# Reordered steps in run 0, a sigmoid on ScalarE, decay and projections at other points, and a factor load in halves

## The chip, the cores and the metric

One Trainium2 chip, a program on all 8 of its cores. Each core computes 2 of 16 sequences with the same instructions; nothing is exchanged between cores. The metric is the device time of the slowest core in microseconds. Before the change it is 295.28 us (median of 3 runs, 295.25 to 295.62).

## What is computed

Six residual steps on x of shape (16, 256, 128), each core with B = 2 sequences n of T = 256 positions, C = 128 channels:

```
x = x + 0.5 * ffn(ln(x))
x = x + mixer(ln(x))             # recurrence, then softmax attention on its output, 16 heads of 8
x = x + 0.5 * ffn(ln(x))
x = x + 0.5 * moe(ln(x))
x = x + gla(ln(x))               # gated linear attention, 16 heads of 8
x = x + 0.5 * moe(ln(x))
```

The two that matter here:

```
gla:  gk = log_sigmoid(x @ Wg1 @ Wg2 + bg2) / 16
      S = exp(gk_t) * S + k_t v_t^T ;  o_t = (S . q_t) * 8**-0.5
      o = o * rsqrt(mean(o*o) + eps) * g_norm ;  g = x @ Wg
      out = (o * (g * sigmoid(g))) @ Wo
moe:  gates = sigmoid(x @ w_gate); one expert of 8 is chosen for each of 8 heads (argmax)
      values = gate * (x @ value_expert) ;  out = softmax(causal(q k^T)) @ values
      sum over heads of gate * (out @ output_expert)
```

## The kernel before

**Stages.** There are four MoE runs r = 0 to 3 (`moe_tensor`, `moe_scalar`, `moe_vector`, `moe_sync`). Runs 0 and 1 are the first MoE step for sequences 0 and 1, runs 2 and 3 the last one. Other stages are woven into each run ("beside"): run 0 has the end of the mixer and the last FFN (`ffn_*`, j = 3) of sequence 1; run 1 has the GLA of sequence 0, run 2 the GLA of sequence 1, run 3 nothing. In its output phase each run also takes in the front of the next run ("following", `moe_front_*`: norm, gate logits, queries, keys, the choice of expert).

**How the order is set.** Each engine's program is written in order, one generator for each stage. A stage yields a point ahead of each of its steps, from a table by engine (`GLA_AT`, `END_AT`, `FFN_AT`, `FRONT_AT`). The run calls `beside.until(point)` at its own points, and all steps whose number is not above that point are then issued. The points of a run are: 0 the start; 1 to 8 behind heads 0 to 7 of the first loop (score rows, largest value, exponentials, one product with an expert and one predicated copy each); 9 to 16 behind heads 0 to 7 of the second loop (probabilities turned, the other eight expert products and copies); 17 behind the weighing; 18 to 33 behind the output groups g = 0 to 15. Run 0 has 100 added to its points. The two `following` and `beside` streams are asked in the order beside, following.

**The output phase.** For g = 0 and 2 VectorE multiplies one bank of weighed values by factors (L1318; half b = 0 or 1). For each g it makes a pick (L1326: mask times values, one of three buffers) and TensorE multiplies it by two output experts into one bank (L1170, eight matmuls). VectorE may be two groups ahead. The last instruction adds the bank to x (L1331), which is also what the next run's GLA statistics wait for.

**The factors.** Once all exponentials of a run are done, VectorE computes 1/sum times the gate (L1309, L1310), TensorE turns it, ScalarE copies it, and SyncE writes it to DRAM (L1261) and reads it back, broadcast over partitions, with two DMAs (L1266). `COEFS_AT` is the head in the second loop at which this is done. One semaphore counts both DMAs; VectorE waits for it ahead of both L1318.

**The recurrence of GLA.** TensorE: low-rank gate input, queries and keys (L1376 to L1378), the gate's second product (L1381) and the values (L427). ScalarE: relu and abs of the gate (L1435, L1436), high part of the values (L437), keys and queries (L1439, L1440), log and exp of the decay. VectorE: low part of the values (`value_low`, L444), then four chunks; in each, TensorE spreads two value rows, VectorE multiplies them by the keys (L465, twice) and scans (L476, twice). GpSimd multiplies four states at a time by the queries (`query_states`, L485), TensorE sums (L495). For the output gate ScalarE copies the gate and its exponential (L1447, L1448), GpSimd adds 1 (L1473), VectorE takes the reciprocal (L1502).

**Waits** are semaphores; an engine stands at a wait with all that is behind it in its own program.

## Time and profile before

| | before |
|---|---|
| time, median of 3 runs | 295.28 us |
| profiled execution | 296.38 us |
| its span on the slowest core (core 1) | 294.6 us |
| spans of the 8 cores | 290.0 to 294.6 us |
| busy on core 1: TensorE, VectorE, ScalarE, GpSimd | 262.6, 213.0, 124.7, 56.9 us |
| share of the chain that ended last: TensorE, VectorE, issue | 51%, 27%, 7% |
| add to x (L1331) at the end of run 0 and of run 3, core 1 | 141.85, 291.88 us |

The profile is one execution, taken by the hardware on every core; lists below are of the core named. In a list in order of time a line has start, duration, engine (PE TensorE, PEld its weight load, DVE VectorE, ACT ScalarE, POOL GpSimd, SP SyncE), line of the kernel, operation, output and inputs, shapes and a count of merged instructions. In brackets stands how long the engine was idle just before, and what ended that idle time. A window line has the busy time of each engine in that stretch and the granted TensorE clock as a share of 2.4 GHz. The rows themselves stand in the section on rows.

### The profile page before, as it was taken

What the parts mean: (1) busy time and instruction counts of PE and PEld (TensorE: products, weight loads), DVE (VectorE), ACT (ScalarE), POOL (GpSimd) and SP (SyncE); (2) the same over time, 40 slices, a digit from 0 to 9 for tenths busy, and PEclk for the clock granted to TensorE, in tenths of its full rate; (3) what the DMA queues carried; (4) which work ended last, traced back from release to release, by engine and by line L of the source; (5) the groups of instructions that cost most, each with busy time, mean ns of one, the idle gap of its engine ahead of it and who ended that gap; (6) DMA issues with size and microseconds to landing.
All of it is one profiled execution on the core that took longest, in us unless ns stands there. A gap on an engine that the chain in (4) does not pass through costs nothing.

```text
span 294.6 us, 5158 instructions; the slowest of 8 cores (290.0 to 294.6 us)
## 1 busy us (share of the span) xinstructions
PE 262.6 (89%) x1933; PEld 198.7 (67%) x1933; DVE 213.0 (72%) x532; ACT 124.7 (42%) x356; POOL 56.9 (19%) x57
## 2 busy tenths in 40 slices
...
GB/s 170 321 334 174 0 2 0 3 0 2 0 4 200 88 75 0 2 0 2 22 238 33 72 2 2 0 0 129 164 5 72 0 0 2 23 163 140 57 2 18
DMA packets 7433, 18.57 MB, mean 63 GB/s; under 512 B 944, under 2 KB 4464, under 8 KB 7152
## 3 DMA queue, kind: packets, MB, share of 16 engines
...
q14 instruction: 10, 0.08, 0.1%
...
## 4 chain that ended last, share of the span: by engine, by line
PE 51%; DVE 27%; issue 7%; POOL 6%; ACT 5%; DMA 3%; POOLq 0%; SPq 0%; DVEq 0%; ACTq 0%
PE bank L1170 14%; DVE all_states L476 5%; PE bank L191 4%; PE bank L1117 4%; PE bank L809 3%; DVE mixer_vaug L1281 3%; PE bank L1119 3%; PE bank L1118 3%; DVE all_turned_place L1326 2%; PE bank L793 2%; DVE all_norm L183 2%; POOL all_rstd L174 2%; PE bank L1102 2%; PE bank L1100 2%; POOL all_prod L485 2%
## 5 line engine op out<-in xcount | busy, mean ns | idle before, releaser
L1281 DVE COPY_PREDICATED mixer_vaug<-moe_onehot,bank 128x512 f32<-128x512 uint32 x64 | 45.1, 728 | 15.9 <-PE bank L1119 15.7
L1170 PE MATMUL bank<-all_pack_moe_o,all_turned_place 128*128 128x128 f32 x352 | 46.8, 283 | 4.3 <-DVE all_turned_place L1326 4.0
L1170 PEld LDWEIGHTS bank<-all_pack_moe_o,all_turned_place 128*128 128x128 f32 x352 | 43.4, 197 | 6.3 <-issue 3.5
L191 PE MATMUL bank<-all_clock_rows 128*128 128x256 bf16 x275 | 38.5, 288 | 1.1 <-POOL all_clock_rows L239 1.1
L1326 DVE TENSOR_TENSOR all_turned_place<-moe_masks,mixer_probs 128x512 f32<-128x512 bf16 x44 | 30.7, 716 | 12.1 <-PE bank L1170 11.9
L1117 PE MATMUL bank<-all_experts_high,moe_n_high 128*128 128x512 f32 x64 | 30.7, 480 | 4.2 <-DVE mixer_vaug L1281 4.1
L191 PEld LDWEIGHTS bank<-all_clock_rows 128*128 128x128 bf16 x275 | 26.8, 103 | 9.6 <-issue 2.9
L1214 ACT ACTIVATE mixer_probs<-mixer_probs,moe_minus_max 128x128 f32<-128x128 f32 x64 | 28.3, 444 | 5.9 <-DVE moe_minus_max L1293 5.8
L476 DVE TENSOR_TENSOR_SCAN all_states<-all_decay,all_states 128x256 f32<-128x256 f32 x32 | 27.5, 899 | 0.0
L1223 ACT ACTIVATE all_turned_place<-bank,moe_top_gate 128x256 f32<-128x256 f32 x64 | 23.2, 418 | 10.0 <-PE bank L1143 9.8
L174 POOL TENSOR_TENSOR all_rstd<-all_var_eps,all_minus_half 128x2 f32<-128x2 f32 x12 | 8.8, 731 | 90.9 <-DVE all_var_eps L169 90.7
L1119 PE MATMUL bank<-all_experts_high,moe_n_low 128*128 128x512 f32 x64 | 25.5, 398 | 0.0
L1118 PE MATMUL bank<-all_low_moe_v,moe_n_high 128*128 128x512 f32 x64 | 25.2, 394 | 0.0
L1170 PE MATMUL bank<-all_pack_moe_o,moe_picked 128*128 128x128 f32 x160 | 22.5, 286 | 1.7 <-DVE moe_picked L1326 1.4
L1170 PEld LDWEIGHTS bank<-all_pack_moe_o,moe_picked 128*128 128x128 f32 x160 | 20.3, 199 | 2.6 <-DVE moe_picked L1326 2.6
L1117 PEld LDWEIGHTS bank<-all_experts_high,moe_n_high 128*128 128x128 f32 x64 | 12.0, 188 | 13.2 <-DVE mixer_vaug L1281 9.9
L485 POOL TENSOR_TENSOR all_prod<-all_states,all_qT 128x1024 f32<-128x1024 f32 x6 | 14.2, 2373 | 30.3 <-DVE all_states L476 30.3
L1293 DVE CUSTOM_DVE_ANT_0 mixer_probs<-bank,all_pack_moe_masks 128x128 f32<-128x128 f32 x64 | 19.0, 355 | 1.0 <-PE bank L1102 0.6
L1326 DVE TENSOR_TENSOR moe_picked<-moe_masks,mixer_probs 128x512 f32<-128x512 bf16 x20 | 15.0, 751 | 2.3 <-PE bank L1170 1.6
L1143 PE MATMUL bank<-all_pack_ffn,mixer_probs 128*128 128x128 f32 x96 | 16.2, 278 | 0.2
L1143 PEld LDWEIGHTS bank<-all_pack_ffn,mixer_probs 128*128 128x128 f32 x96 | 11.4, 140 | 5.7 <-ACT all_turned_place L1223 2.7
L1119 PEld LDWEIGHTS bank<-all_experts_high,moe_n_low 128*128 128x128 f32 x64 | 12.1, 189 | 2.8
...
## 6 DMA issues: line engine op xcount, KB each, us to landing
...
```

What stands on the lines that cost most here:

```text
L191: pe.matmul(k.bank[bank][:, T:2 * T], k.clock_rows[:, 0:P], k.clock_rows[:], start=fresh, stop=True, skip_group_check=True)
L476: dve.tensor_tensor_scan(s.M[:, e, :], s.decay[:, n, :], s.kv[:, e, :], 0.0, ALU.mult, ALU.add).then_inc(s.scan_done, 1)
L485: eng.tensor_tensor(s.prod[:, e, :], s.M[:, e, :], s.qT[:, n, :].unsqueeze(1).broadcast_to([P, D // 2, T]), ALU.mult).then_inc(s.prod_read ...
L1117: pe.matmul(out, high, k.experts_high[:, e, :], start=True, stop=False)
L1118: pe.matmul(out, high, k.experts_low[:, e, :], start=False, stop=False)
L1119: pe.matmul(out, low, k.experts_high[:, e, :], start=False, stop=True).then_inc(s.experts_ready, 1)
L1143: ins = pe.transpose(s_banks[h % 2][:, b * P:(b + 1) * P], s.probs[:, h, b * P:(b + 1) * P], w["ident"])
L1170: ins = pe.matmul(acc[:, t * C:(t + 1) * C], s.picked[g % 3][:, j, t * P:(t + 1) * P], w["moe_o"][:, p, e + j, :], start=(g == 0 and j == ...
L1214: ins = act.activation(s.probs[:, h, at], s.probs[:, h, at], ACT.Exp, scale=-1.0, bias=s.minus_max[:, h, t:t + 1], accum_out=s.sums[:, t * ...
L1223: ins = act.activation(s.probsT[:, h, at], s_banks[h % 2][:, at], ACT.Copy, scale=s.top_gate[:, t * EH + h:t * EH + h + 1])
L1281: dve.copy_predicated(s.values[:, t, :, :], s.onehot[:, t, :, e:e + 1].bitcast(U32).broadcast_to([P, EH, EK]), e_banks[j % 2][:, :].rearra ...
L1326: dve.tensor_tensor(s.picked[g % 3], s.masks[:, p, e:e + 2, :], s.oT[:, p, :].unsqueeze(1).broadcast_to([P, 2, T]), ALU.mult).then_inc(s.p ...
```

## The change

- **Points.** In run 0 the end of the mixer (`END_AT`) and the last FFN (`FFN_AT`) come one step earlier for most steps. The next run's front (`FRONT_AT`) comes one group later on TensorE and, for the norm and the gates, on VectorE. GLA's steps (`GLA_AT`) are at other points on all engines: norm, projections and values earlier, chunks at 7, 8, 10 and 12 instead of 8, 10, 12 and 13, the add to x at 25 instead of 24. Half points are new: the loop of heads asks `beside.until` once more ahead of each pair.
- **GLA on ScalarE.** Keys and queries are copied ahead of the decay's relu and abs, with a semaphore of their own. The sigmoid of the output gate becomes Exp, Ln (with 1 added) and Exp on ScalarE; GpSimd's addition and VectorE's reciprocal go.
- **Recurrence.** Two multiplies of 128x256 by the keys become one of 128x512 (GLA alone, which has no bias).
- **Factors.** `COEFS_AT` is 1 instead of 2 in runs 1 and 2. The factors are loaded with four DMAs, two for each half, and a semaphore for each half.

```diff
-GLA_AT = {"tensor": (3, 5, 6, 7, 8, 9, 11, 12, 14, 17, 18, 22, 23), "scalar": (3, 3, 5, 6, 6, 7, 12, 20, 20, 27, 30),
-          "pool": (2, 8, 13, 13, 14, 14, 14), "vector": (0, 1, 6, 8, 10, 12, 13, 16, 20, 22, 24)}
+GLA_AT = {"tensor": (2.5, 4, 4.5, 6.5, 7, 8, 10, 11, 13, 16, 17, 22, 23), "scalar": (2, 3, 4, 4, 4, 5, 17, 17, 20, 20, 27),
+          "pool": (0, 4, 12, 12, 17, 17, 21), "vector": (0, 0.5, 4.5, 7, 8, 10, 12, 20, 22, 25)}
-END_AT = {"tensor": (115, 116, 117), "scalar": (116,), "vector": (115, 118)}
-FFN_AT = {"tensor": (120, 121), "scalar": (120,), "pool": (118, 119), "vector": (118, 119, 124)}
-FRONT_AT = {"tensor": (25, 26, 26, 27), "scalar": (31, 32, 32, 32), "pool": (20, 20), "vector": (25, 25, 30, 32, 33)}
+END_AT = {"tensor": (114, 115, 116), "scalar": (115,), "vector": (114, 116)}
+FFN_AT = {"tensor": (119, 120), "scalar": (119,), "pool": (116, 118), "vector": (116, 118, 123)}
+FRONT_AT = {"tensor": (26, 27, 27, 28), "scalar": (31, 32, 32, 32), "pool": (25, 25), "vector": (25, 26, 31, 32, 33)}
...
-    for e in (2 * chunk, 2 * chunk + 1):
-        v = v_bank[:, (e % 2) * T:(e % 2 + 1) * T]
-        if v_bias is None:
-            ins = dve.tensor_tensor(s.kv[:, e, :], v, s.kT[:, n, :], ALU.mult)
...
+    if v_bias is None:
+        dve.tensor_tensor(s.kv[:, 2 * chunk:2 * chunk + 2, :], v_bank[:, :].rearrange("p (e t) -> p e t", t=T),
+                          s.kT[:, n, :].unsqueeze(1).broadcast_to([P, 2, T]), ALU.mult).then_inc(s.kv_done, 2)
...
-COEFS_AT = (2, 2, 2, 1)
+COEFS_AT = (2, 1, 1, 1)
...
+        beside.until(AT_HEAD + 2 * p - 0.5)      
...
-    for j in range(2):
-        sp.dma_start(s.coefs[EK * j:EK * (j + 1)],
-                     s.coefs_out.rearrange("(p j) t -> j p t", j=2)[j].unsqueeze(0).broadcast_to([EK, PAIRS, T])
-                     ).then_inc(s.coefs_loaded, 16)
+    for b in range(2):
+        for j in range(2):
+            sp.dma_start(s.coefs[EK * j:EK * (j + 1), 2 * b:2 * b + 2],
+                         s.coefs_out.rearrange("(p j) t -> j p t", j=2)[j, 2 * b:2 * b + 2].unsqueeze(0).broadcast_to([EK, 2, T])
+                         ).then_inc(s.coefs_loaded[b], 16)
...
-            dve.wait_ge(s.coefs_loaded, 32 * (r + 1))
+            dve.wait_ge(s.coefs_loaded[b], 32 * (r + 1))
...
     yield at[2]
+    act.wait_ge(s.qk_psum, n + 1)
+    act.activation(s.kT[:, n, :], v[:, T:2 * T], ACT.Copy)
+    act.activation(s.qT[:, n, :], v[:, 0:T], ACT.Copy).then_inc(s.qkT_ready, 1)
+    yield at[3]
     act.wait_ge(s.qkz_ready, n + 1)
...
-    act.activation(s.gate[:], x[:, 0:TILES * C], ACT.Copy)
-    act.activation(s.gate_exp[:], x[:, 0:TILES * C], ACT.Exp, scale=-1.0).then_inc(s.gate_exp_ready, 1)
+    chain.link(act.activation(s.gate_exp[:], x[:, 0:TILES * C], ACT.Exp, scale=-1.0))
+    act.activation(s.gate[:], x[:, 0:TILES * C], ACT.Copy).then_inc(s.gate_exp_ready, 1)
+    chain.link(act.activation(s.gate_exp[:], s.gate_exp[:], ACT.Ln, bias=1.0))
+    act.activation(s.gate_exp[:], s.gate_exp[:], ACT.Exp, scale=-1.0).then_inc(s.sigmoid_ready, 1)
...
-    pool.tensor_scalar(s.gate_exp[:], s.gate_exp[:], 1.0, None, ALU.add).then_inc(s.one_added, 1)
...
-    dve.wait_ge(s.one_added, n + 1)
-    dve.reciprocal(s.gate_exp[:], s.gate_exp[:]).then_inc(s.sigmoid_ready, 1)
```

## Rows read from the trace of the kernel before

**Rows 1.** The cores: span, mean granted TensorE clock.

```profile
core 0: 290.0 us, clock 0.994
core 1: 294.6 us, clock 0.983
```

**Rows 2.** SyncE in order of time, mask write of run 0, cores 0, 1, 5.

```profile
84.88 0.53 SPq L1249 DMA_DIRECT2D masks_out<-moe_masksT  x1
...
85.76 0.53 SPq L1249 DMA_DIRECT2D masks_out<-moe_masksT  x1
...
86.46 0.53 SPq L1249 DMA_DIRECT2D masks_out<-moe_masksT  x1
```

**Rows 3.** VectorE in order of time, end of run 0, cores 0 and 1.

```profile
138.11 0.42 DVE L1331 SCALAR_TENSOR_TENSOR all_x<-bank,all_x 128x256 f32<-128x256 f32 x1 [0.78 <-PE bank L1170]
...
141.85 0.42 DVE L1331 SCALAR_TENSOR_TENSOR all_x<-bank,all_x 128x256 f32<-128x256 f32 x1 [0.79 <-PE bank L1170]
```

**Rows 4.** Windows, core 0: us, busy PE, PEld, DVE, ACT, POOL, clock, DMA.

```profile
115.00:120.00 5.00, 2.40 (x19) 2.02 (x18) 4.28 (x12) 0.00 (x0) 1.78 (x2) 1.00 0.00 0
120.00:125.00 5.00, 5.00 (x47) 5.00 (x47) 3.99 (x11) 0.38 (x1) 0.08 (x1) 1.00 0.01 3
```

**Rows 5.** The same windows on core 1.

```profile
115.00:120.00 5.00, 2.92 (x25) 2.38 (x20) 3.83 (x12) 0.00 (x0) 1.78 (x2) 0.97 0.00 0
120.00:125.00 5.00, 4.48 (x21) 4.49 (x22) 2.60 (x5) 0.38 (x1) 0.00 (x0) 0.50 0.02 3
```

**Rows 6.** In order of time, core 1, first factor multiply of run 3.

```profile
275.67 0.69 DVE L1318 TENSOR_TENSOR mixer_probs<-bank,moe_coefs 128x512 f32<-128x512 f32 x1 [2.03 <-DMA moe_coefs<-coefs_out]
```

**Rows 7.** In order of time, core 0, output phase of run 0: VectorE, then TensorE.

```profile
113.14 0.69 DVE L1318 TENSOR_TENSOR mixer_probs<-bank,moe_coefs 128x512 f32<-128x512 f32 x1 [1.26 <-PE bank L1156]
115.00 0.42 DVE L910 TENSOR_TENSOR all_x<-all_x,bank 128x256 f32<-128x256 f32 x1 [0.44 <-PE bank L886]
116.27 0.17 DVE L169 TENSOR_SCALAR all_var_eps<-all_mean_var 128x2 f32<-128x2 f32 x1
...
114.81 1.06 PE L1170 MATMUL bank<-all_pack_moe_o,all_turned_place 128*128 128x128 f32 x8
117.08 1.16 PE L1170 MATMUL bank<-all_pack_moe_o,all_turned_place 128*128 128x128 f32 x8 [1.22 <-DVE all_turned_place L1326]
119.62 1.16 PE L1170 MATMUL bank<-all_pack_moe_o,moe_picked 128*128 128x128 f32 x8 [1.38 <-DVE moe_picked L1326]
126.41 0.41 PE L198 MATMUL bank<-all_pack_ffn,all_norm 128*128 128x128 f32 x2 [0.50 <-DVE all_norm L183]
137.01 1.06 PE L1170 MATMUL bank<-all_pack_moe_o,all_turned_place 128*128 128x128 f32 x8
```

**Rows 8.** In order of time, core 1, run 1, around its output phase.

```profile
169.79 0.73 DVE L1281 COPY_PREDICATED mixer_vaug<-moe_onehot,bank 128x512 f32<-128x512 uint32 x1 [0.42 <-PE bank L1119]
...
171.43 1.75 DVE L1502 RECIPROCAL mixer_qk<-mixer_qk 128x256 f32<-128x256 f32 x1 [0.90 <-POOL mixer_qk L1473]
...
173.10 0.63 DVE L1318 TENSOR_TENSOR mixer_probs<-bank,moe_coefs 128x512 f32<-128x512 f32 x1
...
182.56 0.42 DVE L1514 TENSOR_TENSOR all_x<-all_x,bank 128x256 f32<-128x256 f32 x1 [1.32 <-PE bank L1417]
...
186.05 0.41 PE L198 MATMUL bank<-all_pack_ffn,all_norm 128*128 128x128 f32 x2 [1.26 <-DVE all_norm L183]
```

**Rows 9.** In order of time, core 1, one chunk's multiplies by the keys.

```profile
156.74 0.74 DVE L465 TENSOR_TENSOR all_states<-bank,all_kT 128x256 f32<-128x256 f32 x2
```

**Rows 10.** In order of time, core 1, low part of the values.

```profile
153.65 0.69 DVE L444 TENSOR_TENSOR all_v_parts<-bank,all_v_parts 64x512 fp32r<-64x512 f32 x1 [1.59 <-ACT all_v_parts L437]
```

**Rows 11.** In order of time, core 1: a factor multiply; query product and scan.

```profile
160.07 0.18 DVE L1310 TENSOR_TENSOR moe_coef<-moe_coef,moe_top_gate 128x16 f32<-128x16 f32 x1
...
218.45 2.39 POOL L485 TENSOR_TENSOR all_prod<-all_states,all_qT 128x1024 f32<-128x1024 f32 x1 [5.96 <-DVE all_states L476]
...
219.77 1.62 DVE L476 TENSOR_TENSOR_SCAN all_states<-all_decay,all_states 128x256 f32<-128x256 f32 x1
```

More of the change, by code:

```diff
@@ L461, in outer_and_scan @@
     dve.wait_ge(s.v_ready, of(n, chunk + 1, D // 2))
-    for e in (2 * chunk, 2 * chunk + 1):
-        v = v_bank[:, (e % 2) * T:(e % 2 + 1) * T]
-        if v_bias is None:
-            ins = dve.tensor_tensor(s.kv[:, e, :], v, s.kT[:, n, :], ALU.mult)
-        else:
-            ins = dve.scalar_tensor_tensor(s.kv[:, e, :], v, v_bias[:, e:e + 1], s.kT[:, n, :], ALU.add, ALU.mult)
-        ins.then_inc(s.kv_done, 1)
+    if v_bias is None:
+        dve.tensor_tensor(s.kv[:, 2 * chunk:2 * chunk + 2, :], v_bank[:, :].rearrange("p (e t) -> p e t", t=T),
+                          s.kT[:, n, :].unsqueeze(1).broadcast_to([P, 2, T]), ALU.mult).then_inc(s.kv_done, 2)
+    else:
+        for e in (2 * chunk, 2 * chunk + 1):
+            dve.scalar_tensor_tensor(s.kv[:, e, :], v_bank[:, (e % 2) * T:(e % 2 + 1) * T], v_bias[:, e:e + 1],
+                                     s.kT[:, n, :], ALU.add, ALU.mult).then_inc(s.kv_done, 1)
     if chunk == 0:
@@ L955, in moe_stage @@
      s.o_ready, s.oT_ready, s.picked_ready, s.picked_used, s.x_done, s.low_ready, s.masks_turned, s.masksT_ready,
[L956 removed]
+     s.coefs_turned, s.coefsT_ready, s.masks_stored, s.coefs_stored, s.masks_loaded, *s.coefs_loaded) = s.sems(
         "coef_ready", "nT_ready", "q_psum", "q_ready", "k_psum", "k_ready", "logits_psum", "gate_exp_ready",
@@ L959, in moe_stage @@
         "o_ready", "oT_ready", "picked_ready", "picked_used", "x_done", "low_ready", "masks_turned", "masksT_ready",
-        "coefs_turned", "coefsT_ready", "masks_stored", "coefs_stored", "masks_loaded", "coefs_loaded")
+        "coefs_turned", "coefsT_ready", "masks_stored", "coefs_stored", "masks_loaded", "coefs_loaded", "other_coefs_loaded")
     return s
@@ L1258, in moe_sync @@
     if r:
-        sp.wait_ge(s.coefs_loaded, 32 * r)
+        sp.wait_ge(s.coefs_loaded[0], 32 * r)
+        sp.wait_ge(s.coefs_loaded[1], 32 * r)
     for t in range(TILES):
@@ L1301, in moe_vector @@
         largest(2 * p + 1)
+        beside.until(AT_HEAD + 2 * p - 0.5)
         for h in (2 * p, 2 * p + 1):
@@ L1354, in gla_stage @@
     s.minus_bg = s.sb("minus_bg", [P, 1])
-    (s.low_psum, s.low_ready, s.gate_psum, s.gate_exp_ready, s.gate_ready, s.one_added, s.sigmoid_ready, s.o_sq_ready,
+    (s.low_psum, s.low_ready, s.gate_psum, s.gate_exp_ready, s.gate_ready, s.sigmoid_ready, s.o_sq_ready,
      s.z_ready, s.guess_ready, s.on_ready, s.gated_ready, s.on_turned, s.onT_ready, s.out_ready, s.x_done, s.oT_ready,
-     s.o_rows, s.bg_ready) = s.sems(
-        "low_psum", "low_ready", "gate_psum", "gate_exp_ready", "gate_ready", "one_added", "sigmoid_ready", "o_sq_ready",
+     s.o_rows, s.bg_ready, s.qk_psum) = s.sems(
+        "low_psum", "low_ready", "gate_psum", "gate_exp_ready", "gate_ready", "sigmoid_ready", "o_sq_ready",
         "z_ready", "guess_ready", "on_ready", "gated_ready", "on_turned", "onT_ready", "out_ready", "x_done", "oT_ready",
-        "o_rows", "bg_ready")
+        "o_rows", "bg_ready", "qk_psum")
     return s
@@ L1377, in gla_tensor @@
     pe.matmul(v[:, 0:T], w["gla_q"], s.nT[:, n, :], start=True, stop=True)
-    pe.matmul(v[:, T:2 * T], w["gla_k"], s.nT[:, n, :], start=True, stop=True)
+    pe.matmul(v[:, T:2 * T], w["gla_k"], s.nT[:, n, :], start=True, stop=True).then_inc(s.qk_psum, 1)
     yield at[2]
@@ L1437, in gla_scalar @@
     value_high(act, s, u, n)
-    yield at[3]
-    act.activation(s.kT[:, n, :], v[:, T:2 * T], ACT.Copy)
-    act.activation(s.qT[:, n, :], v[:, 0:T], ACT.Copy).then_inc(s.qkT_ready, 1)
     yield at[4]
@@ L1507, in gla_vector @@
     dve.tensor_scalar(s.ms[:], s.ms[:], 1.0 / D, RMS_EPS, ALU.mult, ALU.add).then_inc(s.z_ready, 1)
-    yield at[9]
+    yield at[8]
     refine_root(dve, chain, s, s.ms, n)
```

4 lines of the change are left out of this document (1 added, 3 removed).

## The prediction

> **What bounds the kernel now.** I read the cores first: no two have the same span, core 0 takes 290.0 us and core 1 takes 294.6 [rows 1]. The time is that of the slowest core, so there are two things to price: what every core does, and what only slow cores lose. Comparing one SyncE issue and one VectorE instruction on both cores places the loss: core 1 is 0.88 us behind at 84.88 [rows 2], and 3.74 us behind at 138.11 [rows 3]. So 2.86 us of its 4.6 are lost between. The windows show why: both cores leave TensorE idle after 115 us (2.40 and 2.92 us busy in 5), and on core 1 alone the granted clock is then 0.50, the 1.2 GHz level, for the next 5 us [rows 4, 5]. A last 0.77 us is lost in the final MoE run, where the factor multiply (L1318) waits 2.03 us for the factor load, against 1.26 in run 0, where only TensorE holds it [rows 6, 7].
>
> For what every core does I read the order of time around the places that the diff moves. In the expert-output stage of run 0, TensorE is the worker (a group of L1170 every 0.89 us), but VectorE is late three times: TensorE idles 1.22, 1.38 and 0.50 us [rows 7]. In runs 1 and 2 the scan and the predicated copies keep VectorE full, a 1.75 us reciprocal stands ahead of the factor multiply, and later the residual add holds VectorE 1.32 us, whereafter TensorE idles 1.26 us before the turn for the next run [rows 8].
>
> **Run 0's order.** Attention's last transposes, its residual add, and the following FFN's norm move one step up. The add, statistics and variance take about 1.44 us from 115.00 [rows 7] and stood between the first two picks (L1326). They now stand ahead of the factor multiply, where VectorE idles 1.26 us, so they cost 0.2. The transposes and the projection (L886, 0.44 us of issue) now stand before the weighing, with the ScalarE copy between them: the last predicated copy comes about 0.55 later. Group 0 starts at 115.4 instead of 114.81. From there the stage before takes 137.90 - 114.81 = 23.1 us, the last group at 137.01 plus 0.89 [rows 7]. Its work is 16 x 0.89 = 14.2, plus about 4.2 for the FFN and the next front, so 4.7 are idle. In the new order the norm is applied behind pick 0, its power being done by then, so group 1 starts about 1.2 after group 0 (before: 2.27), and group 2 about 1.35 later (before: 2.54). The following front applies its norm one group later, so that pick 8 fills VectorE's wait for GpSimd's power and TensorE's 0.50 goes. What stays idle is about 0.3, 0.1 and 0.6 (for the low half of the norm, on GpSimd), and small change: 19.8 us in all. Gain 23.1 - 19.8 - 0.6 = 2.7 us. Bounds: 1.9 (the start 1.4 later, if the copy and the transposes wait for each other) and 3.1.
>
> **Runs 1 and 2, outputs.** The GLA add goes one group later, behind pick 7, which needs nothing but TensorE's group 4. In the old clock of run 1, pick 7 then runs inside the 1.32 us wait, the add at 182.56, statistics to 184.0, pick 8 to 184.7, norm to 185.35, turn at 185.6 (now 186.05), group 9 at 186.05. The wait for GpSimd's low half stays (about 0.6). So the turn is 0.45 earlier, and a group of 0.89 that now comes behind it is already done. Gain 0.45 + 0.89 = 1.35, in each run; bounds 0.8 and 1.5.
>
> **Runs 1 and 2, recurrence.** (a) The sigmoid leaves VectorE (1.75) and GpSimd's add for ScalarE, which has been idle by then; Exp, Copy, Ln, Exp at about 0.42 each are done before the weighing is. The factor multiply may start 1.25 after the last predicated copy: in run 1 that copy ends at 170.52, so 171.8 for 173.10 [rows 8]. Gain 1.3. (b) Two multiplies of 128x256 take 0.74 together [rows 9]; one of 128x512 from PSUM takes 0.63 to 0.69 [rows 7, 8]. 4 x 0.05 = 0.2. (c) Norm, projections and the values come two or three steps up: TensorE's GLA products fill its waits. But ScalarE then does keys, decay logs and the high part ahead of exponentials 4 to 7, and VectorE's value_low stands before predicated copy 4: it waits for the high part, which I put at 151.7 (value_low now starts at 153.65, after a wait of 1.59 [rows 10]). From there I add VectorE's own work, each from its start to the next one's start in the dense stretch from 153.65 to 163.24: value_low 0.72, twelve copies at 0.62, two maxima 1.12, four chunks at 1.80, factors 0.39. That is 16.9, to 168.6, without waits. (d) The factors (L1309, L1310) move ahead by one copy, and with the recurrence's chunks earlier they now stand behind chunk 1 and one copy: in the middle of GpSimd's query product (L485). There the trace speaks against the change. The scan that meets that product takes 1.62 us where one of a free pair takes about 0.66; it ends at 221.39, which is 0.55 after GpSimd's product has ended at 220.84 [rows 11]. It seems to have stood until then. The scan reads two SBUF tensors. L1310 also reads two SBUF tensors. It is issued about 1.0 after the product began, of 2.39: it should stand 1.4 us instead of 0.18 [rows 11]. The scan's own loss (1.0 in run 2, about 0.5 in run 1) goes, since chunk 2 comes later.
>
> This is the rule of the Trainium skill, SBUF — State Buffer, in the part on engine and AXI ports: the port pair that VectorE and GpSimd share is held for a whole instruction, and a VectorE instruction with two SBUF inputs blocks against a GpSimd one that reads SBUF. The scan rows agree [rows 11]; no row here shows it for an instruction as short as L1310.
>
> With 168.6 + 1.4 and the ping-pong of the last two copies with TensorE (about 1.1), the last copy ends at 171.1, 0.6 later than before; the factor multiply starts at 172.35 for 173.10. Gain 0.75 in run 1; in run 2, where the scan lost 0.5 more, 1.2. Bounds for each: -0.5 (ScalarE's new block late by one exponential and L1310 as above) and +2.2 (L1310 not held).
>
> **Factor load in halves.** Four DMAs for two, each of half the bytes. The first half needs two issues as before; I expect it to land at least 0.77 earlier, as then only TensorE holds L1318. Worth 0.77 on core 1, nothing on core 0. The second half is issued behind it and needed two us later. Bounds 0 and 0.77.
>
> **Sum.** For a core without loss: 2.7 + 2 x 1.35 + 0.75 + 1.2 = 7.35. The profiled execution took 296.38 us with a span of 294.6, and is 1.1 above the median of 295.28. From 296.38 go 7.35, 0.77 for the factors, and 2.86 for the clock, as the idle time after 115 us that came before its fall goes from 2.6 to about 0.8. Back come 0.7 (cores that start behind, as core 5 at 86.46 [rows 2], become the slowest) and 1.0, my choice between 0 and 2.86, for a fall elsewhere. That is 286.7. Against the median, which has less of such losses to give back, I take 286.5.
>
> **Rivals.**
> (A) L1310 is not held. For: it is short. Against: the scan rows. 1.2 us more in each run: 284.1. Chance 0.15.
> (B) ScalarE becomes the bound of the recurrence. Its block of some 3 us stands ahead of exponentials 4 to 7, all of which the factors wait for. Runs 1 and 2 then give nothing before their outputs: 286.5 + 1.95 = 288.5, to 290. For: value_low already waits 1.59 for it. Against: it idled later. Chance 0.2.
> (C) The clock still falls on some core in run 0, or in the next front instead: 286.5 + 2.86 = 289.4, to 291. For: TensorE will be only some 3 of 5 us busy between 160 and 170 us, as after 115 before. Against: VectorE is the bound there, so that a fall in that stretch alone is hidden. Chance 0.13.
> (D) Slower than before. TensorE's new gaps behind L1310 bring the 1.2 GHz level not for 5 us but through the weighing, outputs and front of both runs, where TensorE is the bound. One us at that level costs half a us there; from 18 us of it on one core the gain of 9 is eaten. 296.5. Chance 0.03.
> (E) The change does not do what it says: the halves land together with what the whole did. 0.77 stays; inside the forecast's own range.
>
> **How the numbers follow.** Forecast 0.49 (285 to 288.3). The range 283.0 to 290.5 takes in A, B and half of C. A measurement of this kernel can tell 0.2%, 0.6 us, from no change. Below 294.7 lie the forecast, A, B and C, together 0.97, of which I leave 0.02 to no change and 0.01 to slower, as all terms could miss together: faster 0.94, same 0.02, slower 0.04.
>
> **What would show it.** The first two gaps of L1170 in run 0 gone, with the granted clock 1.0 from 120 to 125 us on all cores; L1318 in run 1 some 30.0 us after the run's first statistics (before: 30.8); L1310 at about 1.4 us in runs 1 and 2 and 0.18 in 0 and 3; no DMA ahead of the last run's L1318. Wrong would be: exponential 7 ending after 157.5 in run 1's old clock (B), or a window at 0.50 in a front (C).

## The result, and the profile after

The changed kernel takes 292.8 us (median of four, 292.69 to 292.85), the kernel before 295.45 beside it: a ratio of 0.988, 95% interval 0.9847 to 0.9912. It is 1.2% faster: 2.7 us for the 9 forecast, and above the range of 283.0 to 290.5. In some executions of the experiments some cores run at a granted clock of 0.81 for about 150 us (core 4 of a_both from 25 to 175 us), and the times below leave out such executions, the distances such cores; where a kernel has no other execution, no time is given. The profiled execution's slowest core is core 7; the cores (span, mean granted clock), for [rows 1]:

```profile
core 0: 288.7 us, clock 0.976
core 1: 289.7 us, clock 0.982
core 7: 291.0 us, clock 0.965
```

SyncE's mask write marks the same place in every run, and the distance from one to the next shows where the time went. Core 0, in order of time:

```profile
85.25 0.53 SPq L1250 DMA_DIRECT2D masks_out<-moe_masksT  x1
...
137.21 0.49 SPq L1250 DMA_DIRECT2D masks_out<-moe_masksT  x1
...
193.44 0.48 SPq L1250 DMA_DIRECT2D masks_out<-moe_masksT  x1
...
250.57 0.48 SPq L1250 DMA_DIRECT2D masks_out<-moe_masksT  x1
```

On this core, 52.0, 56.2 and 57.1 us. In the kernel before core 0 had 54.8, 55.9 and 56.4. So run 0 gave 2.9 us, for 2.7 forecast; runs 1 and 2, forecast 2.1 and 2.55 us shorter, became 0.4 and 0.8 longer. Over all eight cores, run 0 went from 54.8 to 57.7 us down to 51.9 to 52.0 on each, and the means of runs 1 and 2 from 56.15 and 56.35 up to 56.7 and 57.4.

What answers to [rows 6 to 8], in order of time: run 0's outputs and run 1's residual add on core 0, then the first factor multiply of run 3 on core 1.

```profile
113.93 0.69 DVE L1322 TENSOR_TENSOR mixer_probs<-bank,moe_coefs 128x512 f32<-128x512 f32 x1
...
115.49 2.18 PE L1170 MATMUL bank<-all_pack_moe_o,all_turned_place 128*128 128x128 f32 x16 [0.38 <-DVE all_turned_place L1330]
...
177.65 0.42 DVE L1515 TENSOR_TENSOR all_x<-all_x,bank 128x256 f32<-128x256 f32 x1 [0.72 <-PE bank L1421]
...
270.81 0.69 DVE L1322 TENSOR_TENSOR mixer_probs<-bank,moe_coefs 128x512 f32<-128x512 f32 x1 [1.26 <-PE bank L1156]
```

The gaps of 1.22 and 1.38 us after the first groups of outputs are gone, with 0.38 us left ahead of them; the add waits 0.72 for 1.32; the last run's factor multiply waits for TensorE, 1.26, and no longer for a DMA, 2.03. The windows of core 7 (columns as in [rows 4]; the last but two is the granted clock) show one fall cured and one that is new:

```profile
115.00:120.00 5.00, 4.62 (x43) 3.87 (x39) 4.93 (x10) 0.38 (x1) 1.80 (x2) 1.00 0.01 3
120.00:125.00 5.00, 5.00 (x47) 5.00 (x47) 4.00 (x11) 0.00 (x0) 0.88 (x1) 1.00 0.00 0
...
205.00:210.00 5.00, 4.29 (x29) 3.27 (x26) 4.87 (x15) 4.94 (x21) 0.57 (x1) 1.00 0.59 135
210.00:215.00 5.00, 1.05 (x5) 0.58 (x5) 4.93 (x8) 0.06 (x1) 2.34 (x1) 0.82 0.01 2
215.00:220.00 5.00, 5.00 (x19) 4.52 (x19) 3.08 (x5) 1.74 (x5) 0.00 (x0) 0.50 0.13 26
```

TensorE is busy 4.62 of 5 us after 115, and the clock stays at 1.00, for 0.50 in [rows 5]. But in run 2 it is busy 1.05 of 5 us between 210 and 215, and from 215 the granted clock is 0.50, the 1.2 GHz level. The fall begins while TensorE stands: from 211.5 to 214.9 us it is busy 0.00 us, at a mean clock of 0.75. All eight cores have it in both runs: 0.50 to 0.81 in the window 155 to 160 us, 0.55 to 0.82 from 210 to 215. The rows of that stretch, core 7, VectorE, then GpSimd, TensorE and ScalarE:

```profile
210.36 0.67 DVE L463 TENSOR_TENSOR all_states<-bank,all_kT 128x512 f32<-128x512 f32 x1
211.07 1.27 DVE L476 TENSOR_TENSOR_SCAN all_states<-all_decay,all_states 128x256 f32<-128x256 f32 x2
212.26 0.70 DVE L1284 COPY_PREDICATED mixer_vaug<-moe_onehot,bank 128x512 f32<-128x512 uint32 x1
212.85 0.24 DVE L1313 RECIPROCAL moe_coef<-moe_sums 128x16 f32<-128x16 f32 x1
213.12 1.73 DVE L1314 TENSOR_TENSOR moe_coef<-moe_coef,moe_top_gate 128x16 f32<-128x16 f32 x1
214.78 0.72 DVE L1284 COPY_PREDICATED mixer_vaug<-moe_onehot,bank 128x512 f32<-128x512 uint32 x1
...
212.49 2.34 POOL L485 TENSOR_TENSOR all_prod<-all_states,all_qT 128x1024 f32<-128x1024 f32 x1 [6.91 <-DVE all_states L476]
...
210.52 0.50 PE L1117 MATMUL bank<-all_experts_high,moe_n_high 128*128 128x512 f32 x1 [1.22 <-DVE mixer_vaug L1284]
...
214.91 0.38 PE L1133 MATMUL bank<-all_pack_ffn,moe_coef 128*16 128x128 f32 x1 [3.43 <-DVE moe_coef L1314]
...
215.33 0.27 ACT L1231 ACTIVATE moe_coefsT<-bank 16x128 f32<-16x128 f32 x1 [5.26 <-PE bank L1133]
```

Two things stand here. The factor multiply by the gates (L1314, before L1310) takes 1.73 us for 0.18, and ends at 214.85, when GpSimd's product ends (214.83): the hold of the prediction. And TensorE idles 3.43 us at the turn of the factors (L1133), for which the prediction's sum has no term; only its rival D names gaps of TensorE there. `COEFS_AT` moves three things, not one: the factors on VectorE, their turn in TensorE's order, ahead of the spread and the expert values that it could have computed meanwhile, and ScalarE's copy of the turn. What stands behind the turn in TensorE's program starts only after it (the turn at 214.91, the spread, L452, at 214.95). So TensorE waits for VectorE's chunk 1, a copy, the reciprocal and the held multiply, and then VectorE's next copies wait for TensorE (0.24 us at 217.68 and 1.91 us at 220.32).

### The profile page after: what moved, and what is told of

Same layout as the page of the kernel before. It is cut to its first block, busy times and chain, and to the rows that moved or that the text cites. A ratio compares the mean times of both kernels' runs of the same rounds, so it can differ in the third digit from the quotient of the medians.

```text
span 291.0 us, 5164 instructions; the slowest of 8 cores (288.7 to 291.0 us)
## 1 busy us (share of the span) xinstructions
PE 262.2 (90%) x1933; PEld 201.5 (69%) x1933; DVE 211.5 (73%) x522; ACT 126.3 (43%) x360; POOL 56.4 (19%) x55
## 4 chain that ended last, share of the span: by engine, by line
PE 58%; DVE 26%; issue 6%; ACT 5%; POOL 3%; POOLq 0%; ACTq 0%; DVEq 0%
PE bank L1170 15%; PE bank L191 5%; PE bank L1117 5%; DVE all_states L476 4%; PE bank L1119 4%; PE bank L1118 4%; PE bank L809 3%; DVE mixer_vaug L1284 3%; PE bank L1143 3%; PE bank L793 2%; DVE all_turned_place L1330 2%; PE bank L973 2%; PE bank L1156 2%; PE bank L616 2%; DVE mixer_probs L1322 1%
## 5 line engine op out<-in xcount | busy, mean ns | idle before, releaser
L1170 PE MATMUL bank<-all_pack_moe_o,all_turned_place 128*128 128x128 f32 x352 | 44.7, 278 | 1.4 <-DVE all_turned_place L1330 0.9
L1170 PEld LDWEIGHTS bank<-all_pack_moe_o,all_turned_place 128*128 128x128 f32 x352 | 41.5, 192 | 3.4 <-DVE all_turned_place L1330 1.7
L1330 DVE TENSOR_TENSOR all_turned_place<-moe_masks,mixer_probs 128x512 f32<-128x512 bf16 x44 | 31.5, 739 | 8.7 <-PE bank L1170 8.3
L476 DVE TENSOR_TENSOR_SCAN all_states<-all_decay,all_states 128x256 f32<-128x256 f32 x32 | 26.0, 855 | 0.5
L174 POOL TENSOR_TENSOR all_rstd<-all_var_eps,all_minus_half 128x2 f32<-128x2 f32 x12 | 9.5, 789 | 85.3 <-DVE all_var_eps L169 85.2
L1170 PE MATMUL bank<-all_pack_moe_o,moe_picked 128*128 128x128 f32 x160 | 21.7, 278 | 0.7 <-DVE moe_picked L1330 0.7
L1170 PEld LDWEIGHTS bank<-all_pack_moe_o,moe_picked 128*128 128x128 f32 x160 | 19.5, 192 | 1.2 <-DVE moe_picked L1330 1.2
L1143 PE MATMUL bank<-all_pack_ffn,mixer_probs 128*128 128x128 f32 x96 | 17.5, 295 | 0.0
L1143 PEld LDWEIGHTS bank<-all_pack_ffn,mixer_probs 128*128 128x128 f32 x96 | 12.7, 151 | 5.1 <-ACT all_turned_place L1224 2.1
L1330 DVE TENSOR_TENSOR moe_picked<-moe_masks,mixer_probs 128x512 f32<-128x512 bf16 x20 | 13.8, 689 | 2.6 <-PE bank L1170 2.3
```

The costliest lines, as they stand in the source:

```text
L476: dve.tensor_tensor_scan(s.M[:, e, :], s.decay[:, n, :], s.kv[:, e, :], 0.0, ALU.mult, ALU.add).then_inc(s.scan_done, 1)
L1143: ins = pe.transpose(s_banks[h % 2][:, b * P:(b + 1) * P], s.probs[:, h, b * P:(b + 1) * P], w["ident"])
L1170: ins = pe.matmul(acc[:, t * C:(t + 1) * C], s.picked[g % 3][:, j, t * P:(t + 1) * P], w["moe_o"][:, p, e + j, :], start=(g == 0 and j == ...
L1330: dve.tensor_tensor(s.picked[g % 3], s.masks[:, p, e:e + 2, :], s.oT[:, p, :].unsqueeze(1).broadcast_to([P, 2, T]), ALU.mult).then_inc(s.p ...
```

## The experiments

The table has all kernels. Run 0, 1, 2 are mean distances of mask writes over the cores of the profiled execution, in us; the time is the median, and ratio and 95% interval are against the kernel before. The experiments ran in four groups, each with the kernel before beside it, so the ratios compare across them better than the times. The time of b_outputs is a single execution.

| kernel | run 0 | run 1 | run 2 | us | ratio |
|---|---|---|---|---|---|
| before | 55.75 | 56.15 | 56.35 | 295.45 | 1 |
| changed | 51.95 | 56.7 | 57.4 | 292.8 | 0.988 (0.985 to 0.991) |
| a_product_later | 51.95 | 55.0 | 55.1 | 288.9 | 0.972 (0.967 to 0.977) |
| a_turn_late | 51.95 | 55.1 | 55.6 | 289.55 | 0.974 (0.971 to 0.977) |
| a_both | 51.95 | 54.7 | 54.55 | 289.0 | 0.975 (0.971 to 0.979) |
| a_coefs2 | 51.95 | 54.7 | 54.75 | 288.5 | 0.972 (0.970 to 0.974) |
| a_coefs3 | 51.95 | 54.0 | 54.1 | 286.4 | 0.9645 (0.962 to 0.967) |
| a_turn4 | 51.95 | 54.0 | 54.2 | | |
| b_coefs1 | 56.0 | 56.0 | 56.35 | 296.6 | 0.999 (0.997 to 1.002) |
| b_run0 | 51.95 | 55.4 | 55.8 | 290.3 | 0.980 (0.964 to 0.996) |
| b_outputs | 51.95 | 54.9 | 55.4 | 290.0 | |
| b_sigmoid | 55.8 | 54.8 | 54.7 | 294.9 | 0.992 (0.988 to 0.995) |
| b_halves | 55.6 | 56.0 | 56.3 | 295.9 | 0.997 (0.994 to 0.999) |
| b_no_rec | 51.95 | 53.7 | 53.75 | | |
| late_whole | 51.95 | 54.0 | 53.9 | 285.8 | 0.966 (0.962 to 0.970) |
| late_coefs1 | 51.95 | 54.1 | 53.75 | 285.9 | 0.965 (0.962 to 0.968) |
| late_merged | 51.95 | 54.7 | 54.3 | 286.7 | 0.969 (0.965 to 0.972) |
| late_mix | 51.95 | 54.4 | 54.4 | 286.9 | 0.969 (0.965 to 0.973) |

### The place of the factors

a_coefs3 and a_coefs2 are the changed kernel with one constant:

```diff
-COEFS_AT = (2, 1, 1, 1)
+COEFS_AT = (2, 3, 3, 1)    (a_coefs3)
+COEFS_AT = (2, 2, 2, 1)    (a_coefs2)
```

> The changed kernel with one constant different: COEFS_AT = (2, 3, 3, 1), so that in runs 1 and 2 the factors and their turn stand behind the recurrence's third chunk instead of its second. Theory W (the place of the factors): in the changed kernel L1314 stood 1.7 us, TensorE stood 3.4 us at the turn of the factors (L1133), which now is ahead of chunk 3's spread in its order, and the granted clock fell behind it. Moved behind chunk 3, L1314 should take 0.18 us, the wait of 3.4 us should be under 1, and each of runs 1 and 2 should take 1.5 to 2.5 us less on core 0: 288.5 to 290 us in all, for 292.8. Theory V (VectorE is simply full): only the held 1.5 us of L1314 are saved where they count, about 0.5 per run, and the factor round trip comes later, 292. Theory S (ScalarE's new work in front of the exponentials costs the time): no change, 292.8, and if the factors' trip through DRAM now ends behind the last spread, 293.5.

> The changed kernel with COEFS_AT = (2, 2, 2, 1), the value of the kernel before: this part of the change alone is undone, the early recurrence stays. Theory W: in VectorE's order only one predicated copy of 0.6 us comes ahead of the factors, so L1314 still begins inside GpSimd's query product and stands about 1.0 us instead of 1.7; TensorE's turn of the factors waits about as long on VectorE, but one more product is ahead of it, so some 0.5 us less idle. 0.5 to 1 us per run, 291 to 292 us. Theory V: 292.5. Theory S: 292.8.

a_coefs3 takes 6.4 us off the changed kernel, more than theory W asked: 2.7 in run 1 and 3.3 in run 2 (2.1 and 2.9 on core 0). In order of time, run 1, core 0, and the turn on core 1:

```profile
157.99 0.17 DVE L1314 TENSOR_TENSOR moe_coef<-moe_coef,moe_top_gate 128x16 f32<-128x16 f32 x1
...
157.81 0.40 PE L1119 MATMUL bank<-all_experts_high,moe_n_low 128*128 128x512 f32 x1
158.22 0.28 PE L1133 MATMUL bank<-all_pack_ffn,moe_coef 128*16 128x128 f32 x1
...
159.93 0.28 PE L1133 MATMUL bank<-all_pack_ffn,moe_coef 128*16 128x128 f32 x1 [1.49 <-DVE moe_coef L1314]
```

L1314 is not held. On core 0 the turn does not wait either, but core 0 is the exception: on the other seven the turn waits 1.5 us in run 1, where theory W asked for under 1, and their run 1 takes 53.9 to 54.3 us, for 54.1 on core 0. So a wait of 1.5 us costs nothing there. a_coefs2, the value of before, gives 2.0 and 2.6 of it (288.5 us, for 291 to 292 by theory W), though L1314 still meets the product, which has 1.04 us to go:

```profile
155.10 1.07 DVE L1314 TENSOR_TENSOR moe_coef<-moe_coef,moe_top_gate 128x16 f32<-128x16 f32 x1
...
153.78 2.36 POOL L485 TENSOR_TENSOR all_prod<-all_states,all_qT 128x1024 f32<-128x1024 f32 x1 [6.81 <-DVE all_states L476]
...
156.23 0.38 PE L1133 MATMUL bank<-all_pack_ffn,moe_coef 128*16 128x128 f32 x1 [0.20 <-DVE moe_coef L1314]
```

The hold is there, 1.07, but TensorE waits 0.20 (0.9 on the other cores), as it has a spread and an expert product ahead. The gain is more than I gave it. Theories V and S are out: ScalarE's work ahead of the exponentials is the same in all three.

b_coefs1 asks the same of the old recurrence, in the kernel before:

```diff
-COEFS_AT = (2, 2, 2, 1)
+COEFS_AT = (2, 1, 1, 1)
```

> The kernel before with COEFS_AT = (2, 1, 1, 1) alone: the factors of runs 1 and 2 one predicated copy or chunk earlier, in the old order of the recurrence. There the factors come ahead of GpSimd's query product. Theory W: L1310 stays at 0.18 us, and the change costs little by itself, 0 to +0.7 us in all (295.3 to 296.0), since its price comes from the meeting with the early recurrence. Theory P (the earlier place is bad wherever it stands, since TensorE's turn of the factors is then ahead of work that it could do): +1 us or more per run, 297 to 298 us, with TensorE's wait at the turn over 2 us.

```profile
157.25 0.18 DVE L1310 TENSOR_TENSOR moe_coef<-moe_coef,moe_top_gate 128x16 f32<-128x16 f32 x1
...
157.48 0.28 PE L1133 MATMUL bank<-all_pack_ffn,moe_coef 128*16 128x128 f32 x1 [1.17 <-DVE moe_coef L1310]
```

No change (0.999): TensorE does wait 1.17 us at the turn, and it costs nothing there. The earlier place is not bad by itself; it is bad where it meets the early recurrence.

### Hold or wait

Two cures, each for one half. a_product_later lets GpSimd's product wait for the factors, the changed order otherwise untouched; a_turn_late leaves VectorE as changed and moves only the turn and its copy; a_both has both.

```diff
@@ gla_pool (a_product_later, a_both)
     yield at[2]
+    pool.wait_ge(k.moe.coef_ready, n + 2)
     query_states(pool, s, n, 0)
@@ moe_tensor and moe_scalar (a_turn_late, a_both)
+TURN_AT = (2, 3, 3, 1)
-        if h == COEFS_AT[r]:
+        if h == TURN_AT[r]:
```

> The changed kernel, with one wait added on GpSimd: its query product (half 0) waits until the factors (L1314) are done. So L1314 cannot meet that product, and the order on every other engine is unchanged. Theory L (the hold of L1314 alone is the loss): L1314 takes 0.18 us, the turn of the factors on TensorE waits 1.5 us less, and runs 1 and 2 each gain 1.2 to 1.5 us: about 290 us. Theory W (TensorE's order with the factors in front of chunk 3): the turn still waits about 1.9 us, and the product now meets the scan of chunk 2, which stands up to 1 us, so the gain is 0 to 0.7 per run: 291.5 to 292.8 us. In either case the second chunk's scan should read about 1.6 us.

> The changed kernel, with the factors computed on VectorE where the change has them (COEFS_AT = (2, 1, 1, 1)), but their turn on TensorE and its copy on ScalarE where the last experiment had them, at (2, 3, 3, 1). L1314 should still meet GpSimd's query product and stand 1.7 us, but TensorE has its products ahead of the turn. Theory T (the loss is TensorE's wait at the turn, since VectorE waits for TensorE anyway): most of the gain of a_coefs3 comes, runs 1 and 2 each 1.5 to 2.1 us shorter than in the changed kernel, 286.5 to 288.5 us in all. Theory H (the loss is the 1.5 us that VectorE stands, as it is the full engine): runs 1 and 2 each 0.4 to 0.8 us shorter, 291 to 292 us.

> The changed kernel with both cures of the last runs at once, the factors staying at (2, 1, 1, 1) on VectorE: GpSimd's query product waits for L1314, and the turn and its copy come at (2, 3, 3, 1) on TensorE and ScalarE. If what the change lost is the sum of two things (L1314 held, 1.5 us; TensorE standing at the turn and the clock behind it, 1.6 us), runs 1 and 2 take 54.0 to 54.8 us from one mask write to the next, where the changed kernel took 56.7 and 57.4 on average and either cure alone 55.1: 286.5 to 288 us. If the two are one loss that either cure removes, they stay at 55.1: 288.5 to 289.5 us.

a_product_later, core 0, run 1:

```profile
156.10 0.17 DVE L1314 TENSOR_TENSOR moe_coef<-moe_coef,moe_top_gate 128x16 f32<-128x16 f32 x1
...
157.53 2.34 DVE L476 TENSOR_TENSOR_SCAN all_states<-all_decay,all_states 128x256 f32<-128x256 f32 x2
...
156.35 2.39 POOL L485 TENSOR_TENSOR all_prod<-all_states,all_qT 128x1024 f32<-128x1024 f32 x1 [7.76 <-DVE moe_coef L1314]
...
156.33 0.28 PE L1133 MATMUL bank<-all_pack_ffn,moe_coef 128*16 128x128 f32 x1 [1.87 <-DVE moe_coef L1314]
```

L1314 is free again, and the turn waits 1.87, for 3.37 on core 0 of the changed kernel: 1.5 us less, as theory L had it. The scans of chunk 2 take the hold instead, 2.34 us for the pair, in place of 1.27; the first of them takes 1.76, where I had expected about 1.6. So VectorE saved only 1.50 - 1.07 = 0.43 us, and the runs are 1.7 and 2.3 us shorter. Theory L's "about 290 us" is closer to the 288.9 measured than theory W's 291.5 at the least, but both gave too little per run. VectorE's 0.43 us is too little for the gain. The rest goes with TensorE's shorter wait and with the clock, which cores 4 and 6 keep here and no core of the changed kernel kept.

a_turn_late, core 0, run 1, in order of time, then the window 160 to 165 us on cores 0 and 1:

```profile
155.14 1.69 DVE L1315 TENSOR_TENSOR moe_coef<-moe_coef,moe_top_gate 128x16 f32<-128x16 f32 x1
...
158.32 0.27 PE L1134 MATMUL bank<-all_pack_ffn,moe_coef 128*16 128x128 f32 x1
```

```profile
160.00:165.00 5.00, 4.99 (x23) 3.17 (x24) 3.78 (x6) 1.14 (x4) 2.38 (x1) 0.66 0.34 82
...
160.00:165.00 5.00, 4.91 (x37) 2.97 (x35) 4.25 (x8) 2.39 (x7) 2.39 (x1) 1.00 0.34 85
```

The hold is whole, 1.69, the wait is gone, and the runs are 1.6 and 1.8 us shorter. On core 0 the clock fell in this window and its run 1 took 56.1; on core 1 it did not, and 55.0. Theory T's 1.5 to 2.1 us per run came; its total of 286.5 to 288.5 was too low, for 289.55 measured.

With both, the distances of 54.7 and 54.55 us lie in the range of the sum (54.0 to 54.8), the time of 289.0 us in that of the one loss (288.5 to 289.5). The gains do not add up: the first cure gives 1.7 and 2.3, the second 1.6 and 1.8, and both together 2.0 and 2.8. The cores whose clock stayed at 1.00 through the recurrences and weighings of both runs say more (hold of L1314 and wait at the turn as on these cores, in us):

| kernel, cores | run 1 | run 2 | hold | wait |
|---|---|---|---|---|
| a_turn_late, 1, 3, 7 | 54.95 | 55.1 | 1.7 and 1.8 | 0 |
| a_product_later, 4, 6 | 54.5 | 54.55 | none | 1.9 |
| a_both, 0, 1, 6, 7 | 54.5 | 54.5 | none | 0 |
| a_coefs3, 2, 4, 6 | 53.9 | 54.0 | none | 1.5 and 1.6 |

A wait of 1.9 us at the turn costs nothing here (a_product_later and a_both), and the hold at L1314, in place of the shorter one at the scan, 0.45 and 0.6 us (a_turn_late and a_both). In the changed kernel no core kept its clock in either run. Its core 0, with a hold of 1.67 and 1.73 us and a wait of 3.37 and 3.44 us, takes 56.2 and 57.1 us, 1.3 and 2.0 more than a_turn_late in this table; that belongs to the long wait and the fall of the clock together. So the hold and the early turn are not two prices that add: the hold lengthens the wait from 1.9 to 3.4 us, and most of the time is lost behind the long one.

### What the rest of the change is worth

b_run0 takes the rows `END_AT`, `FFN_AT` and `FRONT_AT` of the change; b_outputs also `GLA_AT`'s last VectorE point; b_sigmoid the sigmoid on ScalarE; b_halves the two semaphores.

```diff
-END_AT = {"tensor": (115, 116, 117), "scalar": (116,), "vector": (115, 118)}
+END_AT = {"tensor": (114, 115, 116), "scalar": (115,), "vector": (114, 116)}
 ... (FFN_AT, FRONT_AT as in the change)
@@ b_outputs: GLA_AT
-"vector": (0, 1, 6, 8, 10, 12, 13, 16, 20, 22, 24)}
+"vector": (0, 1, 6, 8, 10, 12, 13, 16, 20, 22, 25)}
@@ b_sigmoid: GLA_AT "scalar", seventh point 12 -> 17; Ln and Exp in gla_scalar
-    dve.reciprocal(s.gate_exp[:], s.gate_exp[:]).then_inc(s.sigmoid_ready, 1)
```

> The kernel before with the three rows END_AT, FFN_AT and FRONT_AT of the change alone. Theory as in the prediction: run 0 ends 2.7 us earlier on a core that kept its clock (measured in the whole change: 2.9), and 5.7 on one that lost it after 115 us; runs 1 and 2 unchanged at 55.8 and 56.4 us from one mask write to the next. 290 to 291.5 us. Rival: the granted clock falls in another stretch instead, and the slowest core keeps half of its loss: 292 to 293 us.

> The kernel before with run 0's order (END_AT, FFN_AT, FRONT_AT) and VectorE's last point of GLA_AT at 25 in place of 24: the residual add of runs 1 and 2 behind pick 7. With run 0's order alone these runs took 55.4 and 55.8 us. By the prediction's output term (1.35 per run, of which 0.4 in run 1 is already there with the later front) they should take 54.4 to 54.9 us each: 289 us or a little less. Rival: the turn for the next run waits for GpSimd's low half and nothing more comes: 55.4 and 55.8, 290.3 us.

> The kernel before with the sigmoid moved alone: GpSimd's add and VectorE's reciprocal (1.75 us) gone, Ln and Exp on ScalarE in their place, after its step of exponentials. By the prediction's term (a) the factor multiply of runs 1 and 2 starts 1.25 us behind the last predicated copy, 1.3 us earlier than now: 2.6 us in all, 292.7. Rival: only 0.5 to 1 per run, since something else (the factor load, GpSimd's gate product ahead of its next norm) ends next: 293.5 to 294.5. Rival: ScalarE's table or its place costs as much: 295.3.

> The kernel before with the factor load in two halves and a semaphore for each, alone. By the prediction: nothing on cores whose factor multiply waited only for TensorE (36.2 to 35.4 us from the last mask write to the end is the whole effect, on slow cores), so 0 to 0.8 us: 294.5 to 295.3. Rival (four issues land later than two): +0.3 to +0.8 us, 295.6 to 296.1.

Run 0 is 52.0 us on all eight cores of b_run0, for 54.8 or 54.9 on four of before, 56.2 to 56.4 on three, and 57.7 on core 1. The executions between 289.85 and 293.44 make its interval wide. The later front gives another 0.5 us in each of runs 1 and 2, and the add behind pick 7 another 0.5: 1.0 per run for the 1.35 forecast, and run 2 of b_outputs, 55.4 us, lies above the 54.4 to 54.9 expected. The sigmoid gives 1.2 in run 1 (on the cores that kept their clock) and 1.6 in run 2, for 1.3 each. Its ratio of 0.992 stands for 2.4 us, for the 2.6 forecast. The halves, alone, give 0.3% (0.1 to 0.6%): no core takes more than 38.2 us from the last mask write to the end, for 38.9 on core 1 of before.

That understates them. In the last run of the kernels that still load the factors whole, the factor multiply waits for the load for up to 2.7 us (b_run0), 3.5 (b_outputs) and 3.4 (b_coefs1) in the profiled execution, and on core 7 of b_sigmoid:

```profile
273.46 0.69 DVE L1318 TENSOR_TENSOR mixer_probs<-bank,moe_coefs 128x512 f32<-128x512 f32 x1 [4.91 <-DMA moe_coefs<-coefs_out]
```

That core takes 44.3 us from the last mask write to the end. With the halves the same multiply waits 1.26 us on all eight cores of b_halves, the changed kernel and late_whole, and in no kernel with the halves does a core take more than 38.8 us. What makes the whole load land later in these kernels than in the one before was not tested.

b_no_rec puts these four together, with recurrence, factors and multiplies where they were before, and late_whole is the same kernel again; late_coefs1 adds the early factors to it, late_merged the merged multiply, late_mix to that the change's last points for ScalarE and GpSimd.

```diff
@@ late_coefs1
+COEFS_AT = (2, 1, 1, 1)
@@ late_merged: outer_and_scan
-            ins = dve.tensor_tensor(s.kv[:, e, :], v, s.kT[:, n, :], ALU.mult)
+        dve.tensor_tensor(s.kv[:, 2 * chunk:2 * chunk + 2, :], v_bank[:, :].rearrange("p (e t) -> p e t", t=T),
+                          s.kT[:, n, :].unsqueeze(1).broadcast_to([P, 2, T]), ALU.mult).then_inc(s.kv_done, 2)
@@ late_mix: GLA_AT
-"scalar": (3, 3, 5, 6, 6, 7, 17, 20, 20, 27, 30), "pool": (2, 8, 13, 13, 14, 14, 14)
+"scalar": (3, 3, 5, 6, 6, 7, 17, 17, 20, 20, 27), "pool": (2, 8, 13, 13, 17, 17, 21)
```

> The kernel of b_outputs plus the sigmoid on ScalarE and the factor halves: the whole change without its early recurrence, its merged multiply and its earlier factors. By the terms measured alone (run 0 2.9, outputs 1.0, sigmoid 1.1 per run) runs 1 and 2 should take 53.5 to 54.2 us each, 286.5 to 288 us. Theory W (the early recurrence was worth little and cost 3 us per run by the place of the factors): this kernel is level with a_coefs3 within 1 us. Rival (the early recurrence is worth about 1 us per run by itself): 288 to 289 us, 2 us behind a_coefs3.

> The kernel of b_no_rec again (run 0's order, outputs, sigmoid, halves; recurrence and factors where they were before): its time in executions without a disturbed die. Theory W (the early recurrence gains nothing by itself): ratio to before 0.961 to 0.967, as a_coefs3 (0.9645), some 286 us. Rival (it gains 0.65 us per run by itself, as the prediction's walk has it without the hold): 0.969 or more.

> The kernel of late_whole with COEFS_AT = (2, 1, 1, 1). Theory M (the loss comes from the meeting of early factors with the early recurrence): L1310 stays at 0.18 us, and runs 1 and 2 stay at 53.7 us, within 0.3. Rival P (the earlier place costs by itself, as soon as nothing else is late): +0.5 to +1.5 us per run.

> The kernel of late_whole with the merged multiply of keys and values (one instruction of 128x512 for two of 128x256). The prediction's term (b): 0.05 us for each of four chunks, 0.2 us per run, if VectorE is what the recurrence waits for: 53.5 us for 53.7. Rival: TensorE is what it waits for by then, and nothing changes.

> The kernel of late_merged with ScalarE's and GpSimd's points of the change for the recurrence's outputs (GLA_AT scalar 17, 17, 20, 20, 27 and pool 17, 17, 21 at their ends). From factor multiply to the next mask write the late kernel takes 25.4 us, the changed one 25.1: 0.3 us less per run if those points do it, 53.2 us, 285 to 286 us in all, the best of all. Rival: GpSimd's gate product, later now, is waited for: +0.3 per run.

The terms add up: 55.85 - 1.0 - 1.2 is 53.65 in run 1 and 56.35 - 1.0 - 1.6 is 53.75 in run 2, and the cores that kept their clock take 53.7 and 53.75. late_whole's 285.8 us, a ratio of 0.966, is level with a_coefs3 (0.9645), without its early recurrence. late_coefs1 takes 53.7 too, so early factors cost nothing here either (theory M). The merged multiply costs 0.3 us per run on cores that kept their clock (53.7 to 53.95, 53.75 to 54.05), where the prediction had a gain of 0.2. One chunk on core 0, late_whole and then late_merged:

```profile
154.09 0.75 DVE L465 TENSOR_TENSOR all_states<-bank,all_kT 128x256 f32<-128x256 f32 x2
154.76 1.26 DVE L476 TENSOR_TENSOR_SCAN all_states<-all_decay,all_states 128x256 f32<-128x256 f32 x2
```

```profile
153.55 0.69 DVE L463 TENSOR_TENSOR all_states<-bank,all_kT 128x512 f32<-128x512 f32 x1
154.27 1.27 DVE L476 TENSOR_TENSOR_SCAN all_states<-all_decay,all_states 128x256 f32<-128x256 f32 x2
```

From the start of the multiply to that of the scan it is 0.67 with two instructions and 0.72 with one: the merged one is the shorter to read (0.69 for 0.75), but the scan starts only when it has ended. In the first chunk it is 0.66 (150.69 to 151.35) and 0.77 (150.01 to 150.78). In run 1 that makes 0.11 + 3 x 0.05 = 0.26 us, the 0.3 seen. a_coefs3 has the merged multiply too and takes 53.9 and 54.0 on such cores, as late_merged does: so the early recurrence by itself, factors out of its way, is worth nothing. late_mix gives nothing more. a_turn4 neither:

```diff
+COEFS_AT = (2, 3, 3, 1)
+TURN_AT = (2, 4, 4, 1)
```

> The best version so far (factors at (2, 3, 3, 1) on VectorE) with the turn on TensorE and ScalarE one head later, at (2, 4, 4, 1). There TensorE still stood 1.5 us at the turn on core 1 (none on core 0), as VectorE's last copies came behind a held scan. Theory: 0.3 to 0.8 us less per run on such cores, 285 to 286 us. Rival: the factor load then lands after TensorE's weighing and the factor multiply waits for a DMA: 0 to +1 us per run, 286.5 to 288 us.

Its turn waits on no core, and the four cores counted take 53.9 to 54.3 and 54.0 to 54.5 us, as those of a_coefs3 (53.9 to 54.3, 54.0 to 54.3): the wait of 1.5 us at the turn was not what the runs waited for.

## Why the prediction was wrong, step by step

- **Run 0's order:** 2.7 forecast, 2.9 measured on core 0, 2.8 in b_run0. Right, and by its mechanism: the gaps of [rows 7] went as described.
- **Clock in run 0:** 2.86 to come back on the slow core. Right, on every core: core 1's run 0 went from 57.7 to 52.0, 2.9 by the order and 2.8 by the clock. All eight cores have windows at 1.00 from 120 to 125.
- **Outputs of runs 1 and 2:** 1.35 forecast each, 1.0 measured, in the bounds (0.8 to 1.5).
- **(a) Sigmoid:** 1.3 forecast for each run, 1.2 and 1.6 measured. Right.
- **(b) Merged multiply:** 0.2 gain forecast, 0.3 loss measured. The step compared the 0.74 of a pair [rows 9] with the 0.63 to 0.69 of one, durations; the next instruction's start was what mattered.
- **(c) Early recurrence:** a walk of VectorE's own work to 168.6 "without waits", and then 1.1 for the ping-pong. TensorE's waits show in its order, and I walked one engine. By the walk it was worth 0.65 us per run without the hold (the expectation of late_whole has the figure); it is worth 0.
- **(d) Factors ahead of a copy:** this is the step that failed. The hold was right: forecast 1.4 us, measured 1.67 and 1.73, and ended by GpSimd's product. But I priced `COEFS_AT` on VectorE alone. In TensorE's order the turn passed a spread and an expert product; TensorE stood 3.4 us, a wait that the sum put at nothing, and the clock fell in it. The recurrence of runs 1 and 2, forecast 0.75 and 1.2 us shorter, came out 1.5 and 2.0 longer (the distances, less 1.0 for the outputs). The place of the factors made runs 1 and 2 of the changed kernel 2.7 and 3.3 us longer than with the factors behind chunk 3 (a_coefs3), 6.0 us, nearly all of the 6.3 between 286.5 and 292.8. Its terms stood in my own text: a chunk of 1.80 us, a copy of 0.62 and the held 1.4, one behind the other on VectorE, and the turn behind them. Laid against TensorE's order, as I had done for run 0, they give its wait.
- **Factor halves:** 0.77 on core 1, nothing on core 0. Right for this pair of kernels: 38.9 us from the last mask write to the end became 38.1 on core 1, and stayed 38.1 on core 0. The bound of 0.77 was too low for kernels with another part of the change: the whole load cost up to 4.91 - 1.26 = 3.65 us there (b_sigmoid).
- **Rivals.** A (not held) is refuted by L1314. B (ScalarE) too: run 1's last exponential ends at 150.5 on core 0. D's mechanism came, TensorE's gap at the factors with the clock's fall, but the clock was low in one or two windows of 5 us of a run, not through its weighing, outputs and front, and it did not eat the whole gain. C named clock falls in the front; they came in the recurrence. The total of 292.8 lay beyond all but D.
- **The sum itself.** Its terms give 296.38 - 7.35 - 0.77 - 2.86 + 0.7 + 1.0 = 287.1, not 286.7, and D's 18 us at half speed give 295.5, not 296.5. Neither decides the miss.

L1314, with two inputs in SBUF, stood until GpSimd's product was done: 1.67 to 1.73 us, 1.07 in a_coefs2, and 0.17 in a_product_later, where they do not meet. A predicated copy, which takes PSUM and one SBUF tensor, takes 0.69 to 0.76 us in all of these kernels, also beside the product. The Trainium skill, SBUF — State Buffer, section "SBUF: two separate sides", states that a VectorE instruction with two SBUF inputs and a GpSimd one that reads SBUF lock each other out of the port pair they share, for the whole instruction. The traces agree, also for an instruction of 0.18 us.

a_coefs3 comes out at 286.4, the time forecast for the change, but that is luck: it is another kernel, in which L1314 is not held, and for that the prediction had 284.1 (rival A). Early recurrence, merged multiply and the outputs gave less in it than forecast.

What stays open: with a_coefs3 the time from factor multiply to the next mask write is 25.1 us, with late_whole 25.4. late_mix did not find its cause. The long wait and the fall of the clock in it are not separated in the changed kernel, as every core has both. And among the cores that kept their clock, a_coefs3 is 0.5 us shorter per run than a_both; the first scan of chunk 2 takes 1.2 us there and 1.7 to 1.8 in a_both, but no run tests whether that is why.
